# First attention: scores and values two slots later, and another split of two batches' key transfers

## The diff under test

Scores of batch b, their exponentials and values, and the turning and finishing of the values stand two slots later than before against the maxima of batch n: in slots 0 and 1 the last two score groups of batch p are made, and scores of batch b begin in slot 2. The drain after the last batch takes these slots over. Keys of batches 1 and 2 are stacked by 12 transfers of SyncE and 12 of GpSimd, in place of 8 and 16; the counts waited for follow. ScalarE's eight query transfers move from the emit ahead of batch 0 to slots 4 to 7 of batches 0 and 1. VectorE takes the first row moments of the drain in slot 3 in place of slot 1.

```diff
+        K_SP_EVEN, K_POOL_EVEN = PIECES[0::2], PIECES[1::2]
+        def even(w):
+            return isinstance(w.b, int) and w.b in (1, 2)
+        def sp_count(slot, times):
+            return (times - 1) * SP_IN + (16 * len(K_SP_EVEN) if slot in (1, 2) else SP_IN)
+        def pool_count(slot, times):
+            return (times - 1) * POOL_IN + (16 * len(K_POOL_EVEN) if slot in (1, 2) else POOL_IN)
-        TASKS = 4
+        TASKS, LAG = 4, 2
...
+        def scores_at(p, b, s):
+            return (p, s + NJ - LAG) if s < LAG else (b, s - LAG)
+        def values_at(p, b, s):
+            return (p, 2 + s // 2) if s < 4 else (b, s // 2 - 2)
+        def turned_at(p, b, s):
+            return (p, 1 + s // 2) if s < 6 else (b, s // 2 - 3)
...
                     for w in ws[1:]:
-                        stack_keys(ws[0], K_SP)
+                        stack_keys(ws[0], K_SP_EVEN)
...
                     for w in ws[-1:]:
-                        stack_keys(w, K_SP[split:])
+                        stack_keys(w, K_SP_EVEN if even(w) else K_SP[split:])
...
-                    at_least(pe, o_free, n.b * NH - (2 if half else 4))
+                    at_least(pe, o_free, n.b * NH - (3 if half else 5))
...
-                        row, g = (p, 3) if s == 1 else (b, s // 2 - 1)
+                        of, j = scores_at(p, b, s)
+                        row, g = values_at(p, b, s)
                         if row is not None and s % 2 == 1:
-                            values(row, g, p.b * NJ + NJ if b is None else b.b * NJ + s)
-                        if b is not None:
-                            scores(b, s)
+                            values(row, g, row.b * NJ + NJ if of is None else of.b * NJ + j)
+                        if of is not None:
+                            scores(of, j)
...
-                        row, g = (p, 2 + s // 2) if s < 4 else (b, s // 2 - 2)
+                        row, g = turned_at(p, b, s)
                         if row is not None and s % 2 == 0:
...
-                        if b is not None:
-                            act.wait_ge(st_full, b.b * NJ + s + 1)
-                            at_least(act, pv_full, b.b * NH + s // 2 - 1)
-                            nc.scalar.activation(Pf[:, s % PB], psST[:C, s % 2, :, 0:SC * T], ACT.Exp, scale=DH ** -0.5).then_inc(exp_done, 1)
+                        of, j = scores_at(p, b, s)
+                        if of is not None:
+                            act.wait_ge(st_full, of.b * NJ + j + 1)
+                            at_least(act, pv_full, of.b * NH + j // 2 - 1)
+                            nc.scalar.activation(Pf[:, j % PB], psST[:C, j % 2, :, 0:SC * T], ACT.Exp, scale=DH ** -0.5).then_inc(exp_done, 1)
...
-                        if len(ws) == 2 and s == 3:
-                            act.wait_ge(q_lo, KD * NG)
-                        if len(ws) == 2 and s >= 3:
-                            stack_queries(act, slice(GB, Q_TURN), Q_ACT[s - 3::5], act_q)
+                        if b is not None and isinstance(b.b, int) and b.b < 2 and s >= 4:
+                            if b.b == 0 and s == 4:
+                                act.wait_ge(q_lo, KD * NG)
+                            stack_queries(act, slice(GB, Q_TURN), Q_ACT[4 * b.b + s - 4:][:1], act_q)
...
-                    for jj, h, a, part in K_POOL:
+                    for jj, h, a, part in K_POOL_EVEN if even(w) else K_POOL:
...
-                        if b is None and p is not None and s == 1:
+                        if b is None and p is not None and s == 3:
                             for r in range(3):
                                 row_moments(r)
```

More of the change, by code:

```diff
@@ L367, in maxima @@
                     if j == 0:
-                        pe.wait_ge(k_sp[n.slot], n.quarter * SP_IN + SP_IN)
-                        pe.wait_ge(k_pool[n.slot], n.quarter * POOL_IN + POOL_IN)
+                        pe.wait_ge(k_sp[n.slot], sp_count(n.slot, n.quarter + 1))
+                        pe.wait_ge(k_pool[n.slot], pool_count(n.slot, n.quarter + 1))
                     at_least(pe, mx_red, n.b * NJ + j - (1 if n.b == 0 else 0))
@@ L501, in project @@
                         if i == 0 and not (isinstance(w.b, int) and w.b < 2):
-                            act.wait_ge(k_sp[(w.slot + 2) % 4], (w.quarter + (w.slot + 2) // 4) * SP_IN)
-                            act.wait_ge(k_pool[(w.slot + 2) % 4], (w.quarter + (w.slot + 2) // 4) * POOL_IN)
+                            other, times = (w.slot + 2) % 4, w.quarter + (w.slot + 2) // 4
+                            act.wait_ge(k_sp[other], sp_count(other, times))
+                            act.wait_ge(k_pool[other], pool_count(other, times))
                         nc.scalar.activation(KS[:, w.odd, 0, i, :], product(w, i)[:, :S], ACT.Identity,
```

## The program it belongs to

```python
q = jnp.einsum('btd,hdk->bhtk', tgt, Wq) + bq[None, :, None, :]
k = jnp.einsum('bsd,hdk->bhsk', src, Wk) + bk[None, :, None, :]
v = jnp.einsum('bsd,hdk->bhsk', src, Wv) + bv[None, :, None, :]
scores = jnp.einsum('bhtk,bhsk->bhts', q, k) * scale
weights = jax.nn.softmax(scores, axis=-1)
out = jnp.einsum('bhts,bhsk->bhtk', weights, v)
h = out.transpose(0, 2, 1, 3).reshape(B, T, H * Dh)
return h @ Wo + bo
```

## Where the time went without the edit

| | us |
|---|---|
| median of 3 runs | 963.38 |
| the profiled execution, its own time | 966.48 |
| span of the profiled execution | 964.8 |
| mean granted TensorE clock, whole span | 0.893 |
| TensorE busy (matmul) | 747.9 (78%) |
| VectorE busy | 607.6 (63%) |
| ScalarE busy | 477.9 (50%) |
| GpSimd busy | 484.4 (50%) |
| first attention, first maxima to last moments | about 39 to 326 |

### Profiler output for the unedited kernel

How to read it: one execution, slowest core, us unless ns; L and a number is a source line. 1 busy time by engine, 2 the same in 40 slices (tenths; PEclk the granted TensorE clock), 3 DMA queues, 4 the chain that set the end, 5 groups by cost and what they waited for, 6 DMA issues and landing times. The chain is left out here.

```text
span 964.8 us, 21105 instructions
## 1 busy us (share of the span) xinstructions
PE 747.9 (78%) x6870; PEld 557.2 (58%) x6903; DVE 607.6 (63%) x1448; ACT 477.9 (50%) x973; POOL 484.4 (50%) x612
## 2 busy tenths in 40 slices
PE   4879888888998489969888888576877638998830
PEld 2445655555566378968656666465776616665420
DVE  6546756657666669973444444377778536667766
ACT  3535645556545377752333333244655326676642
POOL 5798665767720027882000000586866616746465
PEclk9869988989979779998999999789879769999985
DMA  6344343433210228753222221378532112323233
GB/s 162 87 105 121 89 100 80 102 87 89 53 53 3 87 90 261 244 176 122 70 68 71 67 67 50 92 193 207 169 101 75 55 60 89 111 77 95 83 90 101
DMA packets 87664, 98.96 MB, mean 103 GB/s; under 512 B 17260, under 2 KB 77132, under 8 KB 87564
## 3 DMA queue, kind: packets, MB, share of 16 engines
q1 hardware_dynamic: 63212, 65.90, 23.2%
q0 software_dynamic: 16688, 24.85, 9.7%
q10 hardware_dynamic: 7664, 6.89, 2.4%
HBM read 61.03 MB, written 24.38 MB: 89 GB/s over the span
## 5 line engine op out<-in xcount | busy, mean ns | idle before, releaser
L752 DVE TENSOR_REDUCE a_mx<-ps 112x2 f32<-112x750 f32 x128 | 120.1, 939 | 81.8 <-PE ps L373 80.0
L642 POOL DMA_DIRECT2D a_stkK<-a_KS x256 | 122.6, 487 | 22.7 <-issue 19.5
L612 ACT ACTIVATE a_Pf<-ps 125x672 f32<-125x672 f32 x128 | 89.8, 728 | 36.3 <-PE ps L317 35.1
L1791 POOL MEMSET a_half<- 112x2 f32 x1 | 0.1, 93 | 171.1 <-POOLq L89 171.1
L51 PE MATMUL ps<-f_w2hi,f_hh 128*128 (+1 forms) x292 | 80.9, 277 | 3.5 <-DVE f_hl L1504 3.5
L1502 DVE CAST f_hh<-ps 128x512 bf16<-128x512 f32 x41 | 28.4, 692 | 83.9 <-PE ps L1243 83.9
L51 PE MATMUL ps<-f_w2hi,f_hl 128*128 (+1 forms) x292 | 80.8, 277 | 0.0
L51 PE MATMUL ps<-f_w2lo,f_hh 128*128 (+1 forms) x292 | 80.8, 277 | 0.0
L2416 POOL TENSOR_TENSOR f_rl<-f_rf,f_rh 128x512 bf16<-128x512 f32 x34 | 39.4, 1160 | 66.8 <-DVE f_rh L2484 66.7
L2360 ACT ACTIVATE f_rf<-ps,f_ln 128x128 f32<-128x128 f32 x136 | 54.5, 452 | 29.6 <-PE ps L2313 29.6
L51 PE MATMUL ps<-f_w1hi,f_xgThi 128*128 x137 | 52.7, 384 | 21.1 <-DVE f_xgTlo L1495 15.3
(11 more groups left out here) (396 smaller groups left out, 2342.4 us busy)
## 6 DMA issues: line engine op xcount, KB each, us to landing
a_raw<-F_w SPq DMA_DIRECT2D x22, 512.0 KB, 5.6
f_xg<-f_xd SPq DMA_DIRECT2D x75, 128.0 KB, 2.3
f_yd<-f_yo SPq DMA_DIRECT2D x75, 128.0 KB, 1.7
f_raw<-F_w SPq DMA_DIRECT2D x14, 512.0 KB, 4.5
a_ctxF<-ctxT SPq DMA_DIRECT2D x16, 375.0 KB, 3.2
a_stkK<-a_KS POOLq DMA_DIRECT2D x256, 23.4 KB, 2.0
a_cR<-ctx SPq DMA_DIRECT2D x16, 375.0 KB
a_cT_first<-ctxT SPq DMA_DIRECT2D x14, 375.0 KB, 4.4
```

The lines of the kernel that those rows point to most:

```text
L612: nc.scalar.activation(Pf[:, s % PB], psST[:C, s % 2, :, 0:SC * T], ACT.Exp, scale=DH ** -0.5).then_inc(exp_done, 1)
L642: pool.dma_start(stkK[SIDE * h + DH * a:SIDE * h + DH * (a + 1), w.slot, jj], KS[2 * DH * jj + DH * h:2 * DH * jj + DH * (h + 1), w.odd, p ...
L752: nc.vector.reduce_max(mx[:, n.odd, j // JJ, :, j % JJ], maxima_of(n, j)[:T, :, :S], AX).then_inc(mx_red, 1)
```

## On the chip

Run time went down by 3.2%.

The changed kernel takes 933.76 us (median of 4 runs, 930.23 to 938.24) where the kernel before takes 964.55 us (4 runs, 962.49 to 966.38): a ratio of 0.9684, 95% interval 0.9626 to 0.9741. The profiled execution of after has a span of 928.5 us at a mean granted TensorE clock of 0.916, where the one of before has 964.8 us and 0.893, so these two traces stand 36.3 us apart, somewhat more than the medians: before's is the slowest of its four runs and after's the fastest.

The account below looks back on a forecast made before the run. TensorE was taken to set the pace in the first attention, idling most for placed maxima. 963.4 - 16 - 2 - 9 + 3 = 939, said as 943 us for waiting returning at the next limit; range 930 to 957.

Parts of the forecast that it names:

- The waits: minus 16: First attention, TensorE's 12 waits for placed negated maxima ahead of a batch's first scores: 16 of 18.7 us go.
- The clock: minus 9: First attention, TensorE's clock of 0.89: about 21 us of work lost, 9 us given back as slow stretches partly follow waits.
- The keys of batches 1 and 2: minus 2: Stacking 12 pieces each on SyncE and GpSimd: GpSimd ends about 1.9 us sooner, shortening TensorE's batch 1 key wait, minus 2.
- The longer drain: plus 3: After the last batch: its scores and values drain two slots later with little beside them, plus 3 us.
- A next limit: plus 4: Some waiting returns at VectorE's reductions or the exponentials, so 943 us is said in place of 939.
- The strongest way to the other side: Denser TensorE without more clock, waits moving to maxima's banks and exponentials: plus 6 us, about 969; slower by over 0.5%: 0.07.

## Looking back

### Why the prediction was right, and which of its terms were off

The prediction was 943 us, faster, in a range of 930 to 957; 933.76 us was measured, a gain of 31 us where 20 were forecast.

The main cause of the gain is that TensorE no longer idles ahead of the first scores of each batch for the transfers that place the negated row maxima, and no longer runs at the lower clock behind this idling. In the first attention TensorE waited 18.7 us in twelve such waits before the change and in none after, where one new wait of 4.4 us stands ahead of a second half; the mean granted clock of its body went from 0.88 to 0.98, and a batch from between 14.3 and 18.4 us to mostly 13.7 us. In the kernel before, with the first half's placement merely issued ahead of five key transfers that had stood in front of it, and no lag, the twelve waits were gone as well, though nine others, 10.1 us, came up ahead of the second halves; the time was 941.92 us, the body's clock 0.96, and a batch without such a wait took 13.7 us too.

- *The waits: minus 16.* All 18.7 us went. The step held: two slots, some 4 us, are more than the longest of these waits, 2.5 us.
- *The clock: minus 9.* This is the term that was mis-sized. TensorE's busy time in the first attention fell by 20.2 us for the same matmuls. The prediction put 21 us as lost and took less than half of it as given back, on the thought that only part of the slow stretches followed the waits. Nearly all went with them: every full batch from 72.85 us on ran at 1.00. These 11 us are about the miss between 20 and 31; all other terms together were forecast at minus 11 and came to minus 12.4 in the traces. The Trainium skill, on the page "TensorE: Matmul & The Clock Gate", in the section on how the clock gate's oscillation bites in real kernels, has a matmul loop whose waits for transfers, of about 3 to 5 us, make each next tile start at the lower clock; this trace agrees in kind and shows it at a shorter wait, with a batch of 18.30 us at a clock of 0.81 around one wait of 1.94 us.
- *The keys of batches 1 and 2: minus 2.* This term failed. GpSimd did end sooner, after 5.78 us in place of 7.66, and the wait for the keys of batch 1 fell from 3.98 to 1.37 us; with the lag and the old split it was 2.92. But SyncE's twelve pieces for batch 2 took 8.37 us ahead of the second placement of batch 0, and TensorE waited 4.4 us for that one, a wait that the lag with the old split did not have. The term priced the keys and took nothing for what stands behind them in the queue, which the prediction named only among its reasons for a slower kernel. The split alone made the kernel before 0.8% slower (966.64 us, interval 0.4 to 1.1%). The lag without it took 936.68 us, an interval that overlaps that of the whole change, while in the traces, one of each, its first attention was 1.7 us shorter. Whether the split costs anything beside the lag is not settled by these runs; it brings nothing that they show.
- *The longer drain: plus 3.* From the last turn of maxima to the end of the stage it went from 23.7 to 26.5 us. The length is as forecast, but 1.9 of these 2.8 us are busy time of matmuls that stood in the body before (278 in the drain in place of 241), so the loss itself is about 0.9 us, an estimate from these two stages.
- *A next limit: plus 4.* Waits of TensorE for VectorE's maxima, its finish and its negated maxima went from 6.2 to 9.3 us in all, and those for ScalarE's exponentials from 0.6 to 1.7, together about 4 us. The step held.
- *The strongest way to the other side*, denser work without more clock, about 969 us, did not come: the clock rose with the density.

That the lag as such gives slack to exponentials and values is not needed for any of the numbers, and it speaks against it that an unlagged batch without the wait takes 13.73 us, as a lagged one does. What of the last third of the gain is the landing, and what the lag or the transfers moved with it, was not taken apart. The reverse test, the changed kernel with the first half's maxima turned three slots later, brought twelve waits of up to 1.1 us back and took 953.78 us although its scores stayed lagged; it also adds 7.2 us of waiting of other kinds, so it supports the cause without sizing it. With the turn two slots later the twelve waits stayed away (935.83 us), and there the placement began 1.41 us after the turn in place of 2.76, with the key pieces out of the way: the wait in the kernel before was made by the place in SyncE's queue, behind key pieces, as much as by the number of slots.

### What to carry to other kernels

When the busiest engine waits for a small transfer once per round, look in the issuing queue for what stands ahead of it: here an order changed in one line was worth some two thirds of what a software pipeline deeper by two slots was, 941.92 against 933.76 us. Then look at what the move puts behind: here the second half's placement came to stand behind all eight key pieces, and nine new waits, 10.1 us, took back part of the gain. Price such a wait with the slow clock behind it: busy time of the same matmuls, compared between a round with the wait and one without, gives that price, and it was more than the wait itself. The lag costs its drain once, and its gain comes with every round.

### What had not been expected of the hardware

The clock fell around short idling: in the run with the placement issued first a wait of 1.79 us lies in a batch at 0.81, and waits of 1.13 us (kernel before) and of 1.05 and 1.02 us (the change, with the first half's maxima turned in the last slot) lie in batches at 1.00. The wait's length alone does not decide it: one of 1.59 us in the first of these runs kept 1.00 (175.00 to 189.94 us), and its next, of 1.68 us, had 0.90; in the kernel before a batch with one of 1.47 us kept 1.00 (225.07 to 240.34 us), and the next but one, with one of 1.15 us, had 0.89 (254.68 to 270.76 us). Nor does the clock always fall at once: behind the wait of 1.94 us in the kernel before the next group of six score matmuls took 0.57 us, where 0.38 was usual, but behind one of 2.50 us it still took 0.38 (at 159.32) and the following one 0.57 (at 162.57).

The transfers that place maxima are tiny, and yet the scores followed 2.9 us after SyncE had issued the last of the four (137.57 to 140.46 us in the kernel before). In the run with the placement issued first they followed 1.1 us after it (135.40 to 136.49 us) for four transfers of the same size, so the 2.9 us are no fixed price, and what lengthened them is left open. The Trainium skill's page "DMA: Bandwidth & Descriptors", in its section on the anatomy of one DMA on the GpSimd path, states a fixed cost of about 2.0 us whatever the size; GpSimd's key pieces of 23.4 KB here took a median of 2.0 us from issue to landing, which agrees.
